# Two residual additions of the group loop moved from VectorE to TensorE and ScalarE

## What was changed

The transposes of cv into pT become ordinary matmuls with the identity as moving operand, so that they can stay open for accumulation, and for each of the two sequences a further matmul adds the identity times the sequence's 128 by 256 rows of X2. The projection by WO into pM stays open in the same way and gets the same further matmul. ScalarE then copies each finished bank to X2, between its gate of pK and its copy into PAY. VectorE's two additions are gone; its statistics now wait for ScalarE.

```diff
+            def plus_x2(dst, g, b):
+
+                return nc.tensor.matmul(as_tok(dst)[:, b, :], ident, X2[:, bass.ds(G * g + b, 1), :],
+                                        start=False, stop=True)
...
                     for b in range(G):
                         for c in range(NC):
-                            last = nc.tensor.transpose(as_tok(pT)[:, b, c * P:(c + 1) * P],
-                                                       cv[:, (c * G + b) * P:(c * G + b + 1) * P], ident)
+                            nc.tensor.matmul(as_tok(pT)[:, b, c * P:(c + 1) * P],
+                                             cv[:, (c * G + b) * P:(c * G + b + 1) * P], ident,
+                                             start=(c == 0), stop=False)
+                        last = plus_x2(pT, g3, b)
                     last.then_inc(y2_tr.sem, 1)
                 if two:
                     pe.wait_ge(const_in[5], 16 * 2)
                     pe.wait_ge(gated.sem, gated.now(g2))
-                    by_token(pM, lambda k, b: as_chan(yo)[:, k, b * T:(b + 1) * T], WO, wo_mm)
+                    for b in range(G):
+                        for k in range(NC):
+                            nc.tensor.matmul(as_tok(pM)[:, b, :], as_chan(yo)[:, k, b * T:(b + 1) * T], WO[:, k, :],
+                                             start=(k == 0), stop=False)
+                        last = plus_x2(pM, g2, b)
+                    last.then_inc(wo_mm.sem, 1)
...
+            def residual(g, mm, src, ready):
+                act.wait_ge(mm.sem, mm.now(g))
+                nc.scalar.activation(X2[:, bass.ds(G * g, G), :], as_tok(src), ACT.Copy).then_inc(ready.sem, 1)
...
                     gate_out(g, gam_mm, pK, gam, BG, gam_out)
+                if three:
+                    residual(g3, y2_tr, pT, x2_ready)
+                if two:
+                    residual(g2, wo_mm, pM, x1_ready)
                 if four:
                     payload_free(act, g4)
...
-                if three:
-                    dve.wait_ge(y2_tr.sem, y2_tr.now(g3))
-                    nc.vector.tensor_tensor(x2_of(g3), as_tok(pT), x2_of(g3), ALU.add).then_inc(x2_ready.sem, 1)
...
                 if two:
-                    dve.wait_ge(wo_mm.sem, wo_mm.now(g2))
-                    nc.vector.tensor_tensor(x2_of(g2), as_tok(pM), x2_of(g2), ALU.add).then_inc(x1_ready.sem, 1)
                     dve.wait_ge(x1_ready.sem, x1_ready.now(g2))
                     statistics(g2, 1)
```

More of the change, by code:

```diff
@@ L753, in _ @@
         def _(act):
-            for s in (xn_ready, q2_ready, h_ready, xnT_ready, tap0, sig_y, v_out, ksq, qsq, nqk_ready, ig_ready,
+            for s in (xn_ready, q2_ready, h_ready, xnT_ready, x1_ready, x2_ready, tap0, sig_y, v_out, ksq, qsq, nqk_ready, ig_ready,
                       gam_out, og_ready, memsq, d2_ready, osq, d3_ready, oT_out, q2T_ready, y_out, hT_ready,
@@ L908, in _ @@
             for s in (*stats, *aggr, conv, xc_ready, ssum, ssmax, rqk_ready, kv_step, kv_ready,
-                      qn_ready, bt_ready, mem_ready, memvar, r2_ready, o_step, ovar, r3_ready, gated, x1_ready,
-                      prods, redd, x2_ready, rt):
+                      qn_ready, bt_ready, mem_ready, memvar, r2_ready, o_step, ovar, r3_ready, gated,
+                      prods, redd, rt):
                 dve.sem_inc(s.sem, s.per)
```

## The computation

```python
x = x + attn(layernorm(x))            # causal conv, gates, a linear scan, group norms, projection by Wo
x = x + xattn(ctx, ctx, layernorm(x)) # long convolution by a Toeplitz matrix, 16 heads, per channel
x = x + ffn(layernorm(x))             # 32 experts, 4 chosen for each token
```

## Baseline

| | |
|---|---|
| time, median of 3 runs | 611.45 us (611.09 to 612.28) |
| the profiled execution | 612.28 us, span 610.4 us |
| TensorE busy (matmul) | 431.1 us, 71% |
| VectorE busy | 425.9 us, 70% |
| ScalarE busy | 242.7 us, 40% |
| GpSimd busy | 287.1 us, 47% |
| 104.3 to 145.6 us, one iteration | TensorE 33.15, VectorE 36.99, ScalarE 22.04 us busy of 41.30 |
| 215.8 to 257.1 us, one iteration | TensorE 31.09, VectorE 37.39, ScalarE 21.95 us busy of 41.30 |

### One profiled run, no edit

How to read it: one execution, slowest core, us unless ns; L and a number is a source line. 1 busy time by engine, 2 the same in 40 slices (tenths; PEclk the granted TensorE clock), 3 DMA queues, 4 the chain that set the end, 5 groups by cost and what they waited for, 6 DMA issues and landing times.

```text
span 610.4 us, 10546 instructions
## 1 busy us (share of the span) xinstructions
PE 431.1 (71%) x2451; PEld 376.1 (62%) x2452; DVE 425.9 (70%) x1068; ACT 242.7 (40%) x534; POOL 287.1 (47%) x351
## 2 busy tenths in 40 slices
PE   3659969589587785885891940218999999999700
PEld 2548858579477674774791840106888888888500
DVE  2387599798997997998969656223555555555478
ACT  2344434735456456455452331103344343433200
POOL 1060541804827819638458160652655656565600
PEclk9777969789699698897996585558999999999955
DMA  8109055000110200301101064246544545442098
GB/s 314 55 5 324 2 219 212 4 32 2 69 39 1 98 10 0 107 0 35 55 0 49 25 242 175 73 163 174 172 141 145 149 141 152 144 147 68 1 356 331
DMA packets 36028, 67.58 MB, mean 111 GB/s; under 512 B 6547, under 2 KB 27168, under 8 KB 35360
## 3 DMA queue, kind: packets, MB, share of 16 engines
q1 hardware_dynamic: 28320, 49.93, 24.7%
q0 software_dynamic: 7680, 17.33, 7.9%
HBM read 43.37 MB, written 28.05 MB: 117 GB/s over the span
## 4 chain that ended last, share of the span: by engine, by line
PE 40%; DVE 32%; issue 13%; POOL 6%; DMA 4%; ACT 1%; SPq 1%; DVEq 1%; POOLq 0%; ACTq 0%
PE pB L689 11%; PE pY L545 7%; PE pC L702 6%; DVE prod L941 5%; DVE prod L944 5%; PE pA L525 4%; POOL xs_scratch L457 3%; DVE WGU L1282 3%; DVE WGU L950 3%; DMA xs_scratch<-PAY,place 3%; PE pA L681 3%; DVE WGU L1088 2%; POOL z_scratch L496 2%; PE pC L517 2%; PE pC L533 2%
## 5 line engine op out<-in xcount | busy, mean ns | idle before, releaser
L496 POOL DMA_INDIRECT z_scratch<-YB,scol x96 | 94.4, 984 | 76.4 <-issue 52.1
L545 PE MATMUL pY<-YB,TOEP 128*128 128x72 f32 x768 | 98.4, 289 | 5.3 <-ACT YB L765 5.3
L545 PEld LDWEIGHTS pY<-YB,TOEP 128*128 128x128 f32 x768 | 96.4, 206 | 6.5 <-ACT YB L765 6.1
L689 PE MATMUL pB<-WGU,YB 128*128 x384 | 99.5, 382 | 0.0
L457 POOL DMA_INDIRECT xs_scratch<-PAY,place x64 | 70.9, 1108 | 23.3 <-issue 19.1
L689 PEld LDWEIGHTS pB<-WGU,YB 128*128 128x128 f32 x384 | 73.0, 191 | 10.2 <-issue 0.2
L1257 DVE COPY YB<-pY 128x128 f32<-128x128 f32 x96 | 28.0, 292 | 59.5 <-PE pY L697 59.2
L449 POOL TENSOR_TENSOR YB<-ctx_f 128x512 f32<-128x512 f32 (+3 forms) x64 | 65.5, 1057 | 2.8 <-PE pY L545 2.1
L892 ACT ACTIVATE YB<-pB 128x128 f32<-128x128 f32 x96 | 26.7, 278 | 90.8 <-PE pB L689 90.7
L464 POOL MEMSET WGU<- 128x4 f32 x8 | 0.8, 105 | 131.4 <-ACT WGU L782 131.4
L702 PE MATMUL pC<-WDN,YB 128*128 x192 | 57.9, 384 | 0.0
(11 more groups left out here) (161 smaller groups left out, 882.3 us busy)
## 6 DMA issues: line engine op xcount, KB each, us to landing
WGU<-z_scratch SPq DMA_DIRECT2D x16, 512.0 KB, 9.5
YB<-xs_scratch SPq DMA_DIRECT2D x48, 136.0 KB, 2.2
prod<-xs_scratch SPq DMA_DIRECT2D x48, 136.0 KB, 2.1
WGU<-in_w_gu SPq DMA_DIRECT2D x1, 5126.0 KB, 17.4
xs_scratch<-zeros SPq DMA_DIRECT2D x1, 4352.0 KB, 15.4
WDN<-in_w_dn SPq DMA_DIRECT2D x1, 4096.0 KB, 16.1
X<-in_x SPq DMA_DIRECT2D x8, 256.0 KB, 3.4
ctx_f<-in_ctx_t SPq DMA_DIRECT2D x8, 256.0 KB, 2.7
```

What stands on the lines that cost most here:

```text
L496: pool.indirect_dma_start(out=z_dram, out_offset=bass.IndirectOffsetOnAxis(scol[:, u:u + 1], 0), in_=res[u % NR], in_offset=None, bounds_c ...
L545: last = nc.tensor.matmul(pY[:, w % 2, 0:Y2].rearrange("p (c b h n) -> p c b h n", c=NC, b=G, h=2) [:, lc, :, h % 2, :], TOEP[:, h, (lc - ...
L689: last = nc.tensor.matmul(pB[:, (u % 2) * 512:(u % 2) * 512 + 2 * INNER], xgT[u % 2][:, k * P:(k + 1) * P], WGU_E[:, bass.ds(e * NC + k, 1 ...
```

## Expected

It took the loop for a relay from VectorE to TensorE's logits, with the change lengthening TensorE's leg. Terms of 4.3, 7.2, 3.4 and 0.95 us gave 15.9 at most; it took 12, hence 623.5 us, range 617 to 629.

## Measured

The edit cost 2.5% of the run time.

| | before | after |
|---|---|---|
| median | 611.57 us (611.09 to 612.28, 4 runs) | 627.86 us (626.08 to 628.11, 4 runs) |
| ratio | | 1.0251, 95% interval 1.0217 to 1.0285 |
| span of the profiled execution | 610.4 us | 626.1 us |
| TensorE busy | 431.1 us | 451.3 us |
| VectorE busy | 425.9 us | 414.4 us |

The account below looks back on a forecast made before the run.

Parts of the forecast that it names:

- Which engine bounds the stage: Main loop: VectorE, busy 37 of 41.3 us, is not the limit, since it idles 3.01 us until TensorE's logits arrive.
- ScalarE's copies fit before hn: ScalarE in each iteration: two copies, about 0.6 us each, and the later copy into PAY finish before hn is wanted.
- The work: TensorE's leg up to the logits: identity matmuls 0.95 us twice, cv's transposes as matmuls 0.54 more; 2.4 us per iteration.
- The idle time that absorbs: TensorE's wait before the transposes of hn: only its 0.96 us can be filled, by the factors for hn coming earlier.
- three middle iterations: Middle of the loop: each loses 2.4 less 0.96 us, 1.45 us, together 4.3 us.
- the early ones: First two iterations with stage three, charged like the last full one: no idle time before hn's transposes, 2.4 us each, 7.2 together.
- The drain: Loop's end at the low clock: WO's two identity matmuls about 1.7 us, cv's part about as much again, 3.4 together.
- The filling of the pipeline: Start of the kernel, before the steady loop: the change adds 0.95 us.
- The sum: Whole kernel: middle, early and last iterations, drain and filling add to 15.9 us at most.
- some of the early and late parts should be hidden: Early and late parts of the kernel: a discount on the summed loss, from 15.9 us at most to 12.

## Looking back

### Why the prediction was right, and which terms were off

**The main cause.** The change adds 2.18 us of TensorE work per iteration to the one stretch that TensorE itself sets, from the gate projection WIG to the router's logits, and takes 1.37 us from VectorE at a place where VectorE afterwards waits for those logits. With TensorE's added matmuls alone (on zeros, VectorE still adding) the kernel took 627.5 us, where the full change took 627.9 and the kernel before 611.6. With ScalarE's copies in place of VectorE's additions and no added matmul (the residual terms left out) it took 610.7. So the loss comes with TensorE's matmuls, and ScalarE's copies together with the additions that they replace cost nothing. Not all of it is the work itself: the profiled executions differ by 15.7 us, and by the estimate from the table below some 4.6 of these are the low clock, which came to lie on critical matmuls in three iterations of six.

**Which engine bounds the stage: right.** The prediction said that VectorE, at 37 of 41.3 us busy, was not the limit in this stage, because it stood idle for 3.01 us until the logits. After the change it does 1.4 us less per iteration and idles 4.04 us. Where WIG ran at the high clock, the stretch from WIG to the logits was 16.23 us both in the changed kernel and with TensorE's matmuls alone, where VectorE still adds. The prediction also said that ScalarE's copies fit before hn, the router's normalized input, is wanted: ScalarE had it ready at 239.32 us, and TensorE came to its transposes at 240.20.

**The work: slightly too large.** It said that the matmuls add 2.4 us per iteration. Starts of matmuls give 2.18: the part of cv went from 0.44 to 1.76 us, WO's from 1.73 to 2.59. The prediction had used the busy length of whole groups (1.89, 1.14 and 0.60 us), and those hold the fill of the pipeline as well; the distance from start to start doesn't.

**The idle time that absorbs: right in kind, and too small in effect.** It said that only TensorE's 0.96 us of idle time before the transposes of hn could absorb, so that the three middle iterations (the third to the fifth in the table below) lose 1.45 us each. Two of them lost 0.45 and 0.44. TensorE's part, from WIG to the logits, grew by 1.00 (15.23 to 16.23 us): the idle time went, and with it about 0.2 us more that TensorE had lost around that wait. Then VectorE's part, from the logits to the next WIG, got 0.45 to 0.56 us shorter (26.07 to 26.08 us before, 25.52 to 25.62 after), which the prediction had not counted. The logits now come later relative to GpSimd's own stream of products over SBUF, and VectorE's first product meets less of a running GpSimd operation. Before, GpSimd's operation starts at 236.60 and its next one at 237.50, and VectorE's product takes 1.64 us from 236.84 (timelines of narrow windows):

```profile
236.60 0.93 POOL L449 TENSOR_TENSOR YB<-ctx_f 128x448 f32<-128x448 f32 x1
...
236.84 1.64 DVE L941 TENSOR_TENSOR prod<-YB,WGU 128x512 f32<-128x512 f32 x1
...
237.50 1.53 POOL L449 TENSOR_TENSOR YB<-ctx_f 128x384 f32<-128x384 f32 x1
```

After, the same product starts only 0.11 us ahead of the change of GpSimd's operations and takes 1.09:

```profile
245.36 1.09 DVE L961 TENSOR_TENSOR prod<-YB,WGU 128x512 f32<-128x512 f32 x1
...
245.47 1.54 POOL L449 TENSOR_TENSOR YB<-ctx_f 128x384 f32<-128x384 f32 x1
```

Both products end 0.98 us after GpSimd's next operation began, and the 0.55 us that the product lost is the 0.66 - 0.11 us that it started later relative to GpSimd. The Trainium skill, page "SBUF — State Buffer", section "SBUF: two separate sides", says that VectorE, in an operation with two SBUF inputs, and a GpSimd operation that reads SBUF share a port pair as an exclusive lock, so that the one that comes second waits for the whole of the first. The traces agree: 0.66 and 0.11 us are what was left of GpSimd's operation when the product began. The same holds beyond these two. In the middle iterations of the kernel before, GpSimd begins its products 0.41 to 0.43 us after the logits begin, and VectorE's first two products take 3.01 to 3.03 us; in the changed kernel it begins 0.12 to 0.13 us ahead of them, and they take 2.46 to 2.47. With only the first residual on TensorE there is an iteration with 0.62 and 3.23 us, and with the first residual's matmul moved into a gap one with 0.51 and 3.10. No run took GpSimd's products away, so this cause is read from traces and not tested.

**The third middle iteration, and the early ones: a term was missing.** The prediction charged the full 2.4 us in the first two iterations with stage three and in the last full one, 7.2 us, and the runs show 3.86 (the part from WIG to the logits), 2.70 and -0.05, 6.5 in all. The third middle iteration lost 2.28, not 1.45. The difference is where the low clock falls. In the changed kernel WIG and the matmuls behind it ran at the lower of the clock's two levels in three of six iterations, and each time the stretch up to the logits was 17.9 to 18.0 us, not 16.2. The six iterations with stage three, in us, kernel before / changed kernel:

| iteration | WIG | from WIG to the logits | from the logits to the next WIG |
|---|---|---|---|
| 1 | 1.97 / 3.64 | 14.04 / 17.90 | 25.68 / 25.47 |
| 2 | 2.91 / 2.80 | 15.00 / 17.91 | 26.07 / 25.57 |
| 3 | 1.97 / 1.97 | 15.27 / 16.22 | 26.08 / 25.52 |
| 4 | 1.97 / 1.97 | 15.23 / 16.23 | 26.07 / 25.62 |
| 5 | 1.97 / 3.66 | 15.23 / 17.96 | 26.08 / 25.54 |
| 6 | 2.94 / 1.97 | 15.74 / 16.23 | |

Windows of 1 us in the fifth of the changed kernel (length, PE busy, then the granted clock):

```profile
265.00:266.00 1.00, 1.00 (x11) 1.00 0.13 48
266.00:267.00 1.00, 1.00 (x7) 0.55 0.00 0
267.00:268.00 1.00, 0.44 (x3) 0.50 0.00 0
...
272.00:273.00 1.00, 1.00 (x4) 0.53 0.00 0
273.00:274.00 1.00, 1.00 (x6) 1.00 0.00 0
```

The grant is half (1.2 of 2.4 GHz) for some 6.5 us; TensorE had been busy throughout the microsecond before it fell. That costs about 5.1 us over the loop (1.68, 1.69 and 1.74 against 16.22). Before, a low stretch lay on WIG twice, and TensorE's part took 0.96 and 1.70 us more than the 14.04 of an iteration with neither low clock nor idle time. As the idle time then vanished, this cost at most 0.51 us (15.74 against 15.23), which leaves the 4.6 us named above. The amount of TensorE's work alone doesn't tell where the low clock falls: it lay on WIG in five iterations of six with ScalarE's copies and no added matmul, and in none with all of the added work and one matmul of it moved. What puts it there is open.

**The drain: mis-sized.** For the end of the loop, with no further group coming in, the prediction charged 3.4 us at the low clock, for WO's and cv's additions together, once. By its own rows cv's part there would have been more than WO's, since its transposes become matmuls as well. From the transposes of cv to the statistics the way grew by 2.55 us (5.36 to 7.91), since the clock rose in the middle of them, and then the last group's second addition came on the chain again, which had been left out: 4.54 us for 1.97. Behind the last stretch the loss is 5.0 us. The filling of the pipeline, charged with 0.95 us, lost 1.06.

**The sum.** The terms came to 15.9 us and the spans differ by 15.7. That is largely luck: the prediction had 1.1 too much in the middle iterations and 0.7 in the others against 1.6 too little in the drain and 0.1 in the filling, and the measured parts hold 4.6 us of low clock for which it had no term. Without that the three middle iterations would have lost about 1.4 us together (0.45, 0.44 and 0.54), where it charged 4.3. The prediction then took 12, "some of the early and late parts should be hidden", and 623.5 us. That discount is the step that failed: in the first two iterations all of the 2.18 us of work came through, and the drain lost more than was charged. The time, 627.9, lies inside the range of 617 to 629 and near its end. No row had shown a place for the early and late parts to hide in.

**What makes the added work costly is its place.** With only the first residual on TensorE, 0.86 us of added work disappeared in the 0.96 us of idle time, in the one iteration that had that idle time and WIG at the high clock in both kernels: the logits were 41.33 us apart, against 41.34 before. The whole kernel took 617.0 us. In its trace TensorE's part lost 0.87 and 0.50 us in the first two iterations, and 1.37 and 1.14 us in two middle ones, where the low clock lay on WIG. With the first residual's matmul issued ahead, in a gap in which TensorE waits 1.5 us for VectorE, the full change took 619.3 us in place of 627.9, and an undisturbed stretch from WIG to the logits 15.36 in place of 16.23. But about 5.1 of the 9.5 us between the two profiled executions are the low clock, which didn't lie on WIG once in this kernel. In the three stretches between logits in which WIG ran at the high clock in both, the move saved 0.3 us in all: GpSimd's products began later again, VectorE's first two took 2.99 to 3.21 us in place of 2.46 to 2.47, and once the low clock lay on Toeplitz products instead (24 matmuls in 3.39 us, not 2.90).

### What to carry to other kernels

An engine that is busy 90% of the time does not set every stretch of an iteration if it idles at one point of every iteration for another engine's result: find the wait that closes the loop, and charge a change by what it adds to the stretch between two such waits, and not by busy shares. Moving an addition into a PSUM accumulation was cheap here only where TensorE waited anyway; one 128x512 matmul ahead of the group of matmuls, in an idle gap, does the same as matmuls at its end on the critical stretch. Before a difference of totals is put down to an edit, compare the iterations one by one: a shift of the schedule also moved the low clock (1.7 us an iteration here) and the start of GpSimd's products (about 0.5 us). When the terms of a sum are read off rows, discount none of them for "hidden" without a row with the idle time that would hide it.

### What the runs showed of the hardware

- A float32 transpose of 128x128 costs one instruction, and the same product as an ordinary float32 matmul two: from start to start four took 0.44 us as transposes and 0.90 us as matmuls (two stretches of 0.45, from 231.00 and 231.88 us). The change from transpose to matmul alone costs a fifth of the added work.
- Which matmuls the low clock falls on depends on the schedule. The eight instructions of WIG took 1.97 us at the high clock and up to 3.66 at the low one; in the kernels of this study the low clock lay on it in none to five of six iterations. In the changed kernel each of the three cost about 1.7 us.
- VectorE's first product, the same instruction in both kernels, took 1.64 us when it started 0.66 us before the end of a GpSimd operation and 1.09 us when it started 0.11 us before it.
